# The stage between two graph layers: scores by matmuls of three columns, fixed on partitions, turned, stored and broadcast chunk by chunk

## What was changed

All three scores are now computed per tile with m_hT as the stationary operand and the three columns of a_sb (source, target, ones) moving, so that they come out with nodes on partitions. The two row matmuls go. The marking of nodes that are not valid is done on 128 partitions x 4 columns. The mended target scores are transposed by TensorE to 4 partitions x 128, copied by ScalarE, stored to DRAM by SyncE, and broadcast into dcol chunk by chunk; ScalarE, TensorE and SyncE have one iteration more, and SyncE's wait for the scores of a chunk stands five iterations behind the load of x of that chunk.

```diff
--- before.py
+++ after.py
@@ -69,7 +69,7 @@
         ident = sb("ident", [P, P], BF16)
         identf = sb("identf", [P, P], F32)
         W_sb = sb("W_sb", [P, OUT], F32)
-        a_sb = sb("a_sb", [P, 2], F32)
+        a_sb = sb("a_sb", [P, 3], F32)
         half = sb("half", [P, 1], F32)
         big = sb("big", [P, 1], F32)
         ones_f = sb("ones_f", [P, 1], F32)
@@ -116,8 +116,9 @@
         m_x1T = sb0("m_x1T", [P, 2, CHUNK], F32)
         m_hT = sb0("m_hT", [P, 2, CHUNK], F32)
         m_st = sb0("m_st", [P, CHUNKS, 5, TILES], F32)
-        m_bad = sb0("m_bad", [1, CHUNK], F32)
-        m_d = sb0("m_d", [1, 2, CHUNK], F32)
+        m_bad = sb0("m_bad", [P, 2, TILES], F32)
+        m_dcols = sb0("m_dcols", [P, NT], F32)
+        m_d = sb0("m_d", [TILES, 2, P], F32)
         l0.close()
 
         l1 = ExitStack()
@@ -149,7 +150,7 @@
         ps_t = ps[:, 7, :].bitcast(BF16)
 
         ps_max, ps_x1T = [ps[:, 0, :], ps[:, 1, :]], [ps[:, 2, :], ps[:, 3, :]]
-        ps_h, ps_hT, ps_d, ps_hsum = ps[:, 4, :], ps[:, 5, :], ps[0:1, 6, :], ps[0:1, 7, :]
+        ps_h, ps_hT, ps_d = ps[:, 4, :], ps[:, 5, :], [ps[0:TILES, 6, 0:P], ps[0:TILES, 7, 0:P]]
 
         const_step = sem("const_step")
         const_ready = sem("const_ready")
@@ -210,6 +211,8 @@
         m_hdone = sem("m_hdone")
         m_hout = sem("m_hout")
         m_ddone = sem("m_ddone")
+        m_dturned = sem("m_dturned")
+        m_dcopied = sem("m_dcopied")
         m_dout = [sem("m_dout0"), sem("m_dout1")]
         d_in = sem("d_in")
         pen_in = [sem("pen_in0"), sem("pen_in1"), sem("pen_in2")]
@@ -283,7 +286,7 @@
             for t in range(TILES):
                 load_adj(0, 0, t)
             sp.dma_start(W_sb[:, :], W).then_inc(w_loaded, 16)
-            sp.dma_start(a_sb[:, :], a.rearrange("(k p) o -> p (k o)", p=P),
+            sp.dma_start(a_sb[:, 0:2], a.rearrange("(k p) o -> p (k o)", p=P),
                          allow_slow_non_contiguous=True).then_inc(w_loaded, 16)
 
             def move_counts(m, slot):
@@ -328,24 +331,28 @@
             sp.wait_ge(layer0_done, 1)
             for t in range(TILES):
                 sp.wait_ge(adj_loaded[t], 16 * (TOTAL + 4))
-            for c in range(CHUNKS + 2):
-                if c < CHUNKS:
-                    if c > 1:
-                        sp.wait_ge(m_added, c - 1)
-                    sp.dma_start(m_x[:, c % 2, :, :], x[c * CHUNK:(c + 1) * CHUNK, :]
-                                 .rearrange("(t p) f -> p t f", p=P)).then_inc(m_xin[c % 2], 16)
-                if c > 1:
-                    sp.wait_ge(m_fixed, c - 1)
-                    sp.dma_start(d_dram[0:1, (c - 2) * CHUNK:(c - 1) * CHUNK], m_d[:, c % 2, :]
-                                 ).then_inc(m_dout[c % 2], 16)
-
-
-            for par in range(2):
-                sp.wait_ge(m_dout[par], 8 * CHUNKS)
+            def spread(c):
+                sp.wait_ge(m_dout[c % 2], 16 * (c // 2 + 1))
+                part = slice(c * CHUNK, (c + 1) * CHUNK)
+                sp.dma_start(dcol[:, part], d_dram[0:1, part].broadcast_to([P, CHUNK])).then_inc(d_in, 16)
+
+            for i in range(CHUNKS + 6):
+                if i < CHUNKS:
+                    if i > 1:
+                        sp.wait_ge(m_added, i - 1)
+                    sp.dma_start(m_x[:, i % 2, :, :], x[i * CHUNK:(i + 1) * CHUNK, :]
+                                 .rearrange("(t p) f -> p t f", p=P)).then_inc(m_xin[i % 2], 16)
+                c = i - 5
+                if 0 <= c < CHUNKS:
+                    sp.wait_ge(m_dcopied, c + 1)
+                    sp.dma_start(d_dram[0:1, c * CHUNK:(c + 1) * CHUNK].rearrange("o (t p) -> (o t) p", p=P),
+                                 m_d[:, c % 2, :]).then_inc(m_dout[c % 2], 16)
+                if 0 <= i - 6 < CHUNKS - 1:
+                    spread(i - 6)
             sp.wait_ge(m_x1done, CHUNKS)
             sp.wait_ge(m_sdone, CHUNKS)
             sp.wait_ge(m_hout, 2 * CHUNKS)
-            sp.dma_start(dcol[:, :], d_dram.broadcast_to([P, N])).then_inc(d_in, 16)
+            spread(CHUNKS - 1)
 
             for t in range(TILES):
                 sp.wait_ge(pen_kept[t], 16 * (TOTAL + 3))
@@ -378,6 +385,7 @@
 
             step(pool.memset(adj_b[:, :, :, :, 0:1], 1.0))
             step(pool.memset(ones_f[:, :], 1.0))
+            step(pool.memset(a_sb[:, 2:3], 1.0))
             for tile in (ident, identf):
                 step(pool.memset(tile[:, :], 0.0))
                 step(pool.affine_select(out=tile[:, :], in_=tile[:, :], compare_op=ALU.not_equal,
@@ -540,9 +548,17 @@
                 act.wait_ge(m_x1turned, c + 1)
                 act.activation(m_x1T[:, c % 2, :], ps_x1T[c % 2], ACT.Copy).then_inc(m_x1Tout, 1)
 
-            for i in range(CHUNKS + 4):
+            def copy_d(c):
+                act.wait_ge(m_dturned, c + 1)
+                if c > 1:
+                    act.wait_ge(m_dout[c % 2], 16 * (c // 2))
+                act.activation(m_d[:, c % 2, :], ps_d[c % 2], ACT.Copy).then_inc(m_dcopied, 1)
+
+            for i in range(CHUNKS + 5):
                 if 0 <= i - 2 < CHUNKS:
                     deviations(i - 2)
+                if 0 <= i - 5 < CHUNKS:
+                    copy_d(i - 5)
                 if 0 <= i - 3 < CHUNKS:
                     take_hidden(i - 3)
                 if 0 <= i - 1 < CHUNKS:
@@ -551,7 +567,7 @@
                     take_x1(i - 2)
 
 
-            act.wait_ge(d_in, 16)
+            act.wait_ge(d_in, 16 * CHUNKS)
 
             def bend(t, par):
 
@@ -752,7 +768,7 @@
             def turn_x1(c):
                 pe.wait_ge(m_x1done, c + 1)
                 if c > 1:
-                    pe.wait_ge(m_sdone, c - 1)
+                    pe.wait_ge(m_fixed, c - 1)
                     pe.wait_ge(m_x1Tout, c - 1)
                 for t in range(TILES):
                     n = c * CHUNK + t * P
@@ -771,18 +787,22 @@
 
             def scores(c):
                 pe.wait_ge(m_hout, 2 * c + 1)
-                if c > 0:
-                    pe.wait_ge(m_fixed, c)
-                pe.matmul(ps_d, a_sb[:, 1:2], m_hT[:, c % 2, :], start=True, stop=True)
-                pe.matmul(ps_hsum, ones_f[:, :], m_hT[:, c % 2, :], start=True, stop=True)
                 for t in range(TILES):
-                    last = pe.matmul(ps_x1T[c % 2][:, t:t + 1], m_hT[:, c % 2, t * P:(t + 1) * P], a_sb[:, 0:1],
+                    last = pe.matmul(ps_x1T[c % 2][:, 3 * t:3 * t + 3], m_hT[:, c % 2, t * P:(t + 1) * P], a_sb[:, 0:3],
                                      start=True, stop=True)
                 last.then_inc(m_ddone, 1)
 
-            for i in range(CHUNKS + 4):
+            def turn_d(c):
+                pe.wait_ge(m_fixed, c + 1)
+                if c > 1:
+                    pe.wait_ge(m_dcopied, c - 1)
+                pe.transpose(ps_d[c % 2], m_dcols[:, c * TILES:(c + 1) * TILES], identf[:, :]).then_inc(m_dturned, 1)
+
+            for i in range(CHUNKS + 5):
                 if i < CHUNKS:
                     turn_max(i)
+                if 0 <= i - 5 < CHUNKS:
+                    turn_d(i - 5)
                 if 0 <= i - 3 < CHUNKS:
                     hidden(i - 3)
                 if 0 <= i - 2 < CHUNKS:
@@ -983,14 +1003,12 @@
 
             def finish_scores(c, n):
                 dve.wait_ge(m_ddone, c + 1)
-                dve.tensor_scalar(m_bad[:, :], ps_hsum, 0.0, BAD, ALU.is_equal, ALU.mult).then_inc(m_step, 1)
+                got = ps_x1T[c % 2][:, 0:3 * TILES].rearrange("p (t k) -> p t k", k=3)
+                tiles = slice(c * TILES, (c + 1) * TILES)
+                dve.tensor_scalar(m_bad[:, c % 2, :], got[:, :, 2], 0.0, BAD, ALU.is_equal, ALU.mult).then_inc(m_step, 1)
+                dve.tensor_scalar(s_all[:, tiles], got[:, :, 0], 1.0 - ALPHA, None, ALU.mult).then_inc(m_sdone, 1)
                 dve.wait_ge(m_step, n + 1)
-                if c > 1:
-                    dve.wait_ge(m_dout[c % 2], 16 * (c // 2))
-                dve.tensor_tensor(m_d[:, c % 2, :], m_bad[:, :], ps_d, ALU.add).then_inc(m_fixed, 1)
-                dve.wait_ge(m_fixed, c + 1)
-                dve.tensor_scalar(s_all[:, c * TILES:(c + 1) * TILES], ps_x1T[c % 2][:, 0:TILES], 1.0 - ALPHA, None,
-                                  ALU.mult).then_inc(m_sdone, 1)
+                dve.tensor_tensor(m_dcols[:, tiles], m_bad[:, c % 2, :], got[:, :, 1], ALU.add).then_inc(m_fixed, 1)
 
             def take_max(c):
                 mx = nodes[:, c * CHUNK:(c + 1) * CHUNK]
@@ -1044,7 +1062,7 @@
                     steps += 1
 
 
-            dve.wait_ge(d_in, 16)
+            dve.wait_ge(d_in, 16 * CHUNKS)
             dve.tensor_scalar(dlow[:, :], dcol[:, 0:N - PW], ALPHA, None, ALU.mult).then_inc(low_ready, 1)
             dve.wait_ge(low_ready, 1)
```

## What the kernel has to compute

```python
# layer 0
x = layernorm(x + max_over_neighbours(x, adj))
# layer 1
h = x @ W
a_src, a_dst = a[:128, 0], a[128:, 0]
e = leaky_relu((h @ a_src)[:, None] + (h @ a_dst)[None, :], 0.2)
valid = (adj > 0) & (h.sum(axis=1) != 0)[None, :]
att = softmax(where(valid, e, -1e9), axis=1)      # then thresholded at 1e-4
...
x = layernorm(x + elu(h + attention @ h))
```

## Where the time went without the edit

| | |
|---|---|
| time, median of 3 runs | 6734.8 us (6734.39 to 6735.8) |
| the profiled execution, its own time | 6733.89 us |
| its span | 6732.2 us |
| mean granted TensorE clock, share of full speed | 0.95 |
| TensorE busy (matmul) | 5782.1 us, 86% of the span |
| VectorE busy | 6092.4 us, 90% |
| ScalarE busy | 4911.3 us, 73% |
| the scores' first VectorE operation (L986), first and last start | 4524.0 and 4693.4 us |
| first operation of layer 1 on VectorE (L1048) starts | 4708.3 us |

### One profiled run, no edit

The page is one execution under the profiler, slowest core; times in us unless marked ns, Lnnn a source line. Parts: engine busy times, 40 slices in busy tenths (PEclk is TensorE's granted clock), DMA queues, the critical chain, the costliest instruction groups (busy, mean ns, idle before and its releaser), DMA issues.

```text
span 6732.2 us, 124150 instructions
## 1 busy us (share of the span) xinstructions
PE 5782.1 (86%) x34108; PEld 3508.1 (52%) x34583; DVE 6092.4 (90%) x7121; ACT 4911.3 (73%) x7980; POOL 5.8 (0%) x34
## 2 busy tenths in 40 slices
PE   4999989999999999999999999985577777777777
PEld 2444434444444444444444444443577777777776
DVE  7999989999999999999999999983999999999997
ACT  6777767767777776777777767662788888888886
POOL 0000000000000000000000000000000000000000
PEclk9999999999999999999999999997788888888888
DMA  4333333333333333333333333321222222222212
GB/s 104 103 95 94 98 82 98 93 91 92 95 92 95 95 93 92 104 95 93 99 95 98 93 92 98 91 78 52 69 69 69 69 68 69 66 71 64 73 62 66
DMA packets 311456, 574.54 MB, mean 85 GB/s; under 512 B 35346, under 2 KB 169190, under 8 KB 310518
## 3 DMA queue, kind: packets, MB, share of 16 engines
q1 hardware_dynamic: 301988, 561.01, 29.5%
q10 hardware_dynamic: 8658, 4.23, 0.3%
HBM read 422.60 MB, written 141.43 MB: 84 GB/s over the span
## 4 chain that ended last, share of the span: by engine, by line
PE 64%; DVE 16%; issue 12%; ACT 5%; DVEq 2%; ACTq 0%; DMA 0%; SPq 0%; another core or an unknown queue 0%
PE ps L667 42%; PE ps L809 10%; DVE best L898 6%; PE ps L801 6%; PE ps L650 3%; PE ps L659 3%; DVE best L915 3%; DVE wts L1123 2%; ACT wts L559 2%; ACT wT L579 2%; ACT pen L565 1%; DVEq L258 0%; DVE sel_all L887 0%; DVEq L964 0%; DVE best L906 0%
## 5 line engine op out<-in xcount | busy, mean ns | idle before, releaser
L667 PE MATMUL ps<-sel_all,parts 128*128 128x512 bf16 x15136 | 3687.0, 382 | 152.9 <-DVE best L898 100.1
L898 DVE TENSOR_TENSOR best<-best,ps 128x1024 f32<-128x1024 f32 x2048 | 2481.2, 1217 | 147.7 <-PE ps L667 123.4
L667 PEld LDWEIGHTS ps<-sel_all,parts 128*128 128x128 bf16 x15600 | 1461.9, 98 | 1806.7 <-DVE best L898 258.4
L440 ACT ACTIVATE code<-ps 128x512 bf16<-128x512 f32 x1050 | 624.1, 594 | 1097.5 <-PE ps L659 999.8
L809 PE MATMUL ps<-hid,wT 128*128 128x128 f32 x8192 | 1086.7, 292 | 43.6 <-ACT wT L579 43.6
L809 PEld LDWEIGHTS ps<-hid,wT 128*128 128x128 f32 x8192 | 1048.7, 208 | 55.4 <-ACT wT L579 55.4
L801 PE MATMUL ps<-identf,wts 128*128 128x128 f32 x4096 | 580.8, 292 | 432.8 <-DVE wts L1123 432.8
L887 DVE TENSOR_SCALAR sel_all<-code,cap_k 128x2560 bf16<-128x2560 bf16 x833 | 734.7, 882 | 59.6 <-DVE best L915 42.9
L801 PEld LDWEIGHTS ps<-identf,wts 128*128 128x128 f32 x4096 | 506.0, 152 | 447.9 <-DVE wts L1123 388.4
L441 ACT ACTIVATE sel_all<-ps,edge 128x512 bf16<-128x512 f32 x1050 | 714.2, 680 | 0.0
L579 ACT ACTIVATE wT<-ps 128x1024 f32<-128x1024 f32 x512 | 518.1, 1028 | 255.7 <-PE ps L809 251.4
(11 more groups left out here) (136 smaller groups left out, 2799.3 us busy)
## 6 DMA issues: line engine op xcount, KB each, us to landing
adj_i<-in_adj SPq DMA_DIRECT2D x848, 317.5 KB, 3.3
pen_scratch<-pen_o SPq DMA_DIRECT2D x844, 158.8 KB, 3.3
pen<-pen_scratch SPq DMA_DIRECT2D x256, 512.0 KB, 4.3
m_x<-in_x SPq DMA_DIRECT2D x16, 256.0 KB, 2.7
dcol<-d_scratch SPq DMA_DIRECT2D x1, 4096.0 KB, 12.3
out_x<-x_all SPq DMA_DIRECT2D x4, 1024.0 KB, 7.5
x_all<-in_x ACTq DMA_DIRECT2D x13, 280.0 KB, 5.2
counts<-code SPq DMA_DIRECT2D x209, 5.0 KB
```

The costliest lines, as they stand in the source:

```text
L440: act.activation(code[:, three_apart[g], q, :], ps_c[:, :], ACT.Copy).then_inc(code_ready, 1)
L667: last = pe.matmul(dst, parts[:, part, blk, :], picked, start=(part == 0), stop=(part == 2))
L898: dve.tensor_tensor(acc, acc, got, ALU.max).then_inc(pair_kept[p], 1)
```

## On the chip

Faster: a run takes 1.2% less time than it did.

| | before | after |
|---|---|---|
| time, median of 4 runs | 6735.3 us (6734.39 to 6737.81) | 6652.28 us (6647.79 to 6657.35) |
| ratio | | 0.9876, 95% interval 0.9861 to 0.9891 |
| span of the profiled execution | 6732.2 us | 6651.0 us |

The change made the kernel 83 us faster (6735.3 - 6652.28). The profile shows where. The stage between the layers runs from VectorE's first taking of a maximum (m_acc, L999 before, L1017 after) to its first operation of layer 1 (dlow): from 4504.8 to 4708.3 us before, 203.5 us, and from 4507.6 to 4627.7 us after, 120.1 us. That is 83.4 us less, the whole gain. In the 692, 700 and 632 us stretches of layer 1 the granted TensorE clock is 0.86, 0.89 and 0.88 in both traces.

What follows compares the result with a forecast made beforehand. The prediction held that no engine fills the stage between the layers and a ring of hand-overs sets its period. Savings of 66 + 5 + 8 = 79 us gave 6656 us, 6642 to 6676 in 8 cases of 10.

Steps and rivals of the forecast that it cites:

- Steady periods: Stage between the layers, 13 chunk periods before the last two: 7.0 us each against 12.1, saving 66 us.
- Draining periods: Stage between the layers, its last two periods (6.4 and 5.4 us before): 5 us saved.
- The end: After the last scores: 4 MB broadcast becomes one last piece with a 256 KB broadcast, some 5 us, so 8 less.
- The head: From the first taking of a maximum to the scores' first VectorE operation; the prediction gave it no term.
- VectorE's chain: Stage between the layers, where the clock is full: VectorE's operations give about 6.4 us a period.
- TensorE's order: Stage between the layers, clock at half: maximum turned, hidden, x1 turned, scores give about 8.3 us a period.
- the small operations: VectorE's scores: two row operations and the source scores become three of about 0.16 us each, some 0.85 us saved.
- The strongest way to slower: Small broadcasts hold SyncE's queue, delaying loads of x: period stays 11.3 us plus a store's wait; about 6750 us; slower 0.01.

## Afterwards

### Why the prediction was right

**The main cause.** The kernel became faster, from 6735.3 to 6652.28 us, because the ring of hand-overs from engine to engine, which is gone through once for each of the 16 chunks in the stage between the layers, shrank from 11.29 to 6.46 us in the mean. That is 72.5 of the 83.4 us by which the stage is shorter in the traces. With the old pieces put back one on top of the other, the stage went from 120.1 us to 140.3 with the two row matmuls, 166.3 with VectorE's two operations on one partition too, 194.6 with the load of x held behind the scores as well, and 203.5 in the kernel before. So the row form of the scores is 46.2 us (20.2 + 26.0), the load 28.3 us, and what is left, above all the end, 8.9 us. The shares depend on the order: holding the load back alone lengthened the stage of the changed kernel by 22.6 us, and the row form put back on top of that by 51.9; freeing the load in the kernel before shortened its stage by 32.6 us. In each of these orders the load is less than the row form. Each of these steps also moved the granted clock (0.66 to 0.93 over the periods), and no run holds it fixed, so a share is the price of a part with what it did to the clock.

**The forecast was 6656 us, and the median is 6652.28.** It came from three terms, 79 us in all, and took nothing for the head.

- *Steady periods, 66 us: from 12.1 to 7.0 us.* Measured 70.4 us: 12.13 us before (4523.95 to 4681.67, 13 periods) and 6.72 after (4524.17 to 4611.49).
- *Draining periods, 5 us.* Measured 2.2 us: 11.8 us for the last two before (4681.67 to 4693.45), 9.6 after (4611.49 to 4621.11). The shorter row form was there, but the first of the two met the clock at half in the kernel after (the eight matmuls of x1 with W took 1.71 us there, 0.91 to 0.96 at full).
- *The end, 8 us.* Measured 8.3. The 4 MB broadcast of 12.28 us became a piece of 3.09 us, and one broadcast put back made the end 14.5 us against 6.6. But the last store is slower: 2.29 us, against 1.14 in that run. In the changed kernel it is issued 0.37 us behind the broadcast of the chunk two before.
- *The head, nothing.* Measured 2.6 us, of which the row matmuls are 1.7: put back, they made the head 18.3 us again, against 16.6.

The Trainium skill, in "DMA: Bandwidth & Descriptors", section "Anatomy of one DMA — SWDGE (gpsimd) path", gives about 2.0 us fixed plus the bytes at 436 GB/s, for another path of issue than this kernel's. By that page, as an estimate, 4 MB takes 11.6 us and 256 KB 2.6 us. The measured 12.28 and 3.09 us are near; the stores of 2 KB in 1.11 and 1.14 us lie under its fixed part.

**Where its picture of the chain was off.** The forecast said that at full clock VectorE's chain sets the period (6.4 us) and at half clock TensorE's order does (8.3 us). In the trace after, the chain runs over TensorE at a granted clock of 0.73 to 0.77 of full, and the clock changes inside a period: in one, the turning of the maximum took 1.11 us (half clock), the eight matmuls by W 0.96 (full). And it left out ScalarE's copy of the hidden values, 0.60 us, which stands between those matmuls and the scores; the turning of x1, which it had counted on the chain, runs beside that copy. Eleven of the 13 steady periods take 6.83 to 7.04 us. The forecast chose 7.0 between its 6.4 and 8.3 without working it out, so that it came this near is in part luck. It also gave VectorE's part too little: it put the small operations at some 0.85 us saved, and from the scores' first operation to the taking of the next maximum 1.50 us passed before (4631.08 to 4632.58) and 0.27 after (4578.41 to 4578.68).

**The load of x.** Before, it was issued behind the store of the chunk three older, whose scores had only just been mended; now the store ahead of it is that of the chunk six older. SyncE's loop has four iterations more for the later stores and the broadcasts, 22 instead of 18, where the description of the change gives it one more. The forecast showed 2.34 us of idle time before the sum in one period and gave the load no term of its own. Freed in the kernel before, the load gave 2.1 us a period (11.29 to 9.19); held back in the changed one, it cost 1.47 (6.46 to 7.93). The idle time before the sum was near to this and no bound of it: in the kernel before 29.2 us of it went and the periods shrank by 31.6; in the changed one 27.3 us came and they grew by 22.1. TensorE's work covers part of the wait in the changed kernel, and the clock moved with it in both (0.82 to 0.86, 0.79 to 0.66); how much each did is not shown.

**The strongest way to slower did not come.** The forecast feared that the small broadcasts would delay the loads of x and keep the period at 11.3 us. They share SyncE's queue with the loads of x, and those became slower, 3.7 us to landing in the median against 2.6 with one broadcast. But the loads are asked for well before they are needed (the last one at 4595.5 us, its sum began at 4606.8): VectorE stood 1.7 us in all before the sums, and the 15 periods are 96.9 us with the pieces and 97.0 without.

### What to carry to other kernels

In a software-pipelined stage in which no engine is full, cost is what stands in the ring from one chunk to the next; look for work there that uses one partition (0.68 us for 1 x 512 against 0.16 us for 128 x 4, the same 512 values) and for a queue whose order puts an urgent load behind a result that is not urgent. Moving that store three iterations back in the queue's program shortened the stage by 32.6 us alone, with no arithmetic changed. A transfer of a whole array after the last result can be cut into pieces behind each chunk, and then only the last piece is paid, here 3.09 us and a store slower by 1.15 (2.29 against 1.14) instead of 12.26.

### What the runs showed that had not been expected

- **More work for TensorE made its other work faster.** With the two row matmuls put back, TensorE was busy 94.27 us of the 114.9 us of the periods instead of 76.37 of 96.9, and the granted clock there was 0.93 instead of 0.79. The two matmuls by W fell from 27.3 to 20.3 us, and TensorE's idle time stayed (20.5 and 20.6 us), so that the added matmuls, 30.6 us of them in the periods, lengthened these by 18.0 us. With VectorE's row operations added, and so more waits for TensorE, the clock was 0.86. With only the load held back in the changed kernel it was 0.66, and with the row form put back on top 0.74. The Trainium skill, in "TensorE: Matmul & The Clock Gate", section "What's actually happening", says that the engine's default state is the throttled one of 1.2 GHz and that activity releases it to 2.4 GHz. The traces agree in direction (0.79 to 0.93), and a pair of 128x512 matmuls takes 1.02 us at full clock and 1.92 at half, or something between (1.76). The mean busy share does not order the runs: the kernel before with the load freed was busy 102.08 of 137.8 us, 74%, at 0.86, the changed one 79% at 0.79, and the changed one with the load held back 74% at 0.66. Why is left open.
- **A small store is slowed by a broadcast issued just ahead of it.** The 2 KB of the last chunk's scores took 1.11 us in the kernel before and 1.14 with one broadcast. It took 2.29 in the changed kernel, 2.31 with the load held back and 2.41 with the row matmuls back, where a broadcast of 256 KB had been issued some 0.4 us earlier. With VectorE's row operations back that broadcast stood 1.58 us ahead, and the store took 1.16 us again. The issue in the timeline and the store in the chain of waits of that kernel:

```profile
4666.70 0.33 SPq L340 DMA_DIRECT2D dcol<-d_scratch  x1
...
4668.28 1.16 DMA d_scratch<-m_d
```
